# Context stage: stacked key parts for the features, sums two tiles at a time, and the two sequences of a pair in alternation

## The diff under test

The features' three matmuls of 512 columns become four of 256: the high and low parts of 64 key dimensions are stacked on the 128 rows of the contraction, against the weight's high part and then its low part, each repeated on both halves. To write this stack, ScalarE and VectorE handle each key block in two halves of 64 partitions, VectorE writing its result to the other half. The sums of two tiles follow each other, two tiles later than before, with four buffers for the features; the sums' bank is no longer cleared before each sequence, but once ahead of the loop, and the first matmul of each half starts the accumulation. Scores and outputs alternate between the two sequences of a pair at each step.

```diff
-                for k in range(2):
-                    pe.wait_ge(t_in[k], DMA * (n + 1))
-                    for m in range(3):
-                        for c in range(DC):
+                for k in range(2):
+                    pe.wait_ge(t_in[k], DMA * (n + 1))
+                for m in range(3):
+                    for c in range(DC):
+                        for k in range(2):
                             ins = pe.matmul(ps[k * SP:(k + 1) * SP, m, 0:KN], q_pair[:, c, k * SP:(k + 1) * SP],
...
-                for k in range(2):
-                    for t in range(KT):
+                for t in range(KT):
+                    for k in range(2):
                         ins = pe.matmul(ps[k * SP:(k + 1) * SP, 2, 0:D], prob_t[:, t, k * SP:(k + 1) * SP],
...
-                    for y, (k, wt) in enumerate(split(k_parts, wf_parts)):
-                        ins = pe.matmul(ps[0:KP, 4 + m % 3, :], k[:, g, t * KP:(t + 1) * KP], wt[:, :],
-                                        start=(y == 0), stop=(y == 2))
+                    for j in range(2):
+                        for y, wt in enumerate((wf_hi, wf_lo)):
+                            ins = pe.matmul(ps[0:KP, 4 + m % 3, j * FQ:(j + 1) * FQ],
+                                            k_stack[:, 2 * g + j, t * KP:(t + 1) * KP], wt[:, :],
+                                            start=(y == 0), stop=(y == 1))
...
-                                    feat[:, t % 2, p // 4, (p % 4) * P:(p % 4 + 1) * P],
-                                    start=False, stop=False, skip_group_check=True)
+                                    feat[:, t % 4, p // 4, (p % 4) * P:(p % 4 + 1) * P],
+                                    start=(t == 0 and p < 2), stop=False, skip_group_check=True)
...
-                pe.matmul(ps[:, 7, :], zero[0:1, 0:P], zero[0:1, :], start=True, stop=True,
-                          skip_group_check=True)
-                for t in range(KT + 1):
+                for t in range(0, KT + 2, 2):
                     if t < KT:
-                        if t % 2 == 0:
-                            values(b, t)
+                        values(b, t)
                         features(b, t)
-                    if t >= 1:
+                        features(b, t + 1)
+                    if t >= 2:
+                        add_sums(b, t - 2)
                         add_sums(b, t - 1)
...
-                    act.activation(k_hi[:, e // 3, (e % 3) * KN:(e % 3 + 1) * KN], ps[:, 4 + e % 3, 0:KN],
-                                   ACT.Identity, bias=b_k[:, e // 3:e // 3 + 1]).then_inc(k_hi_ready, 1)
+                    for j in range(2):
+                        own = slice(j * SP, (j + 1) * SP)
+                        act.activation(k_stack[own, 2 * (e // 3) + j, (e % 3) * KN:(e % 3 + 1) * KN],
+                                       ps[own, 4 + e % 3, 0:KN], ACT.Identity,
+                                       bias=b_k[own, e // 3:e // 3 + 1]).then_inc(k_hi_ready, 1)
...
-                    dve.wait_ge(k_hi_ready, Z + 6 * b + e + 1)
-                    dve.scalar_tensor_tensor(k_lo[:, e // 3, at], ps[:, 4 + e % 3, 0:KN],
-                                             b_k[:, e // 3:e // 3 + 1], k_hi[:, e // 3, at].bitcast(F32),
-                                             ALU.add, ALU.subtract).then_inc(k_lo_ready, 1)
+                    for j in range(2):
+                        dve.wait_ge(k_hi_ready, Z + 12 * b + 2 * e + j + 1)
+                        own, other = slice(j * SP, (j + 1) * SP), slice((1 - j) * SP, (2 - j) * SP)
+                        ins = dve.scalar_tensor_tensor(k_stack[other, 2 * (e // 3) + j, at], ps[own, 4 + e % 3, 0:KN],
+                                                       b_k[own, e // 3:e // 3 + 1],
+                                                       k_stack[own, 2 * (e // 3) + j, at].bitcast(F32),
+                                                       ALU.add, ALU.subtract)
+                    ins.then_inc(k_lo_ready, 1)
```

More of the change, by code:

```diff
@@ L790 @@
 FG = 512
+FQ = 256
 F32R = mybir.dt.float32r
@@ L825, in memory_attention_and_features @@
         w_v = sb("w_v", [P, DC, D])
-        w_kf = sb("w_kf", [P, FG])
+        w_kf = sb("w_kf", [P, FQ])
         wk_hi, wk_lo = wk_parts = parts("wk", [P, DC, D])
         wv_hi, wv_lo = wv_parts = parts("wv", [P, DC, D])
-        wf_hi, wf_lo = wf_parts = parts("wf", [P, FG])
+        wf_hi, wf_lo = parts("wf", [P, FQ])
         b_k = sb("b_k", [P, 2])
@@ L842, in memory_attention_and_features @@
         prob_t = sb("prob_t", [KP, KT, P])
-        k_hi, k_lo = k_parts = parts("k", [P, 2, LK])
-        feat = sb("feat", [KP, 2, 2, FG])
+        k_stack = sb("k_stack", [P, 4, LK], F32R)
+        feat = sb("feat", [KP, 4, 2, FG])
         v_aug = sb("v_aug", [KP, 2, 2, HP, VW])
@@ L852, in memory_attention_and_features @@
                  "kt_mm", "k_hi_ready", "k_lo_ready", "v_mm", "v_sb",
-                 "feat_mm", "feat_act", "feat_dve", "sum_mm", "sum_sb", "sum_turned", "sum_kept")
+                 "feat_mm", "feat_act", "feat_dve", "sum_mm", "sum_sb", "sum_turned", "sum_kept", "zero_ready")
         (r_in, mask_in, w_hi_ready, w_lo_ready, t_hi_ready, t_lo_ready, q_staged,
@@ L856, in memory_attention_and_features @@
          kt_mm, k_hi_ready, k_lo_ready, v_mm, v_sb,
-         feat_mm, feat_act, feat_dve, sum_mm, sum_sb, sum_turned, sum_kept) = (
+         feat_mm, feat_act, feat_dve, sum_mm, sum_sb, sum_turned, sum_kept, zero_ready) = (
             sem("c_" + n) for n in names)
@@ L912, in scores @@
                     pe.wait_ge(t_in[k], DMA * (n + 1))
-                    for m in range(3):
-                        for c in range(DC):
+                for m in range(3):
+                    for c in range(DC):
+                        for k in range(2):
                             ins = pe.matmul(ps[k * SP:(k + 1) * SP, m, 0:KN], q_pair[:, c, k * SP:(k + 1) * SP],
                                             ctx_t[:, k, c, m * KN:(m + 1) * KN],
-                                            start=(c == 0), stop=(c == DC - 1))
+                                            start=(c == 0), stop=(c == DC - 1), skip_group_check=True)
                 ins.then_inc(score_mm, 1)
@@ L932, in attend @@
                 pe.wait_ge(r_in, 2 * DMA * (n + 1))
-                for k in range(2):
-                    for t in range(KT):
+                for t in range(KT):
+                    for k in range(2):
                         ins = pe.matmul(ps[k * SP:(k + 1) * SP, 2, 0:D], prob_t[:, t, k * SP:(k + 1) * SP],
-                                        ctx_r[:, k, t, :], start=(t == 0), stop=(t == KT - 1))
+                                        ctx_r[:, k, t, :], start=(t == 0), stop=(t == KT - 1),
+                                        skip_group_check=True)
                 ins.then_inc(out_mm, 1)
@@ L1005, in sequence @@
                 pe.wait_ge(sum_sb, Z + b)
-                pe.matmul(ps[:, 7, :], zero[0:1, 0:P], zero[0:1, :], start=True, stop=True,
-                          skip_group_check=True)
-                for t in range(KT + 1):
+                for t in range(0, KT + 2, 2):
                     if t < KT:
-                        if t % 2 == 0:
-                            values(b, t)
+                        values(b, t)
                         features(b, t)
-                    if t >= 1:
+                        features(b, t + 1)
+                    if t >= 2:
+                        add_sums(b, t - 2)
                         add_sums(b, t - 1)
+            pe.wait_ge(zero_ready, 1)
+            pe.matmul(ps[:, 7, :], zero[0:1, 0:P], zero[0:1, :], start=True, stop=True,
+                      skip_group_check=True)
             with pe.Fori(0, PAIRS) as n:
@@ L1052, in sequence @@
                 for t in range(KT):
-                    act.wait_ge(sum_mm, Z + KT * b + t - 1)
+                    act.wait_ge(sum_mm, Z + KT * b + t - 3)
                     act.wait_ge(feat_mm, Z + 2 * (KT * b + t) + 1)
-                    act.activation(feat[:, t % 2, 0, :], ps[0:KP, 4 + (2 * t) % 3, :], ACT.Relu) \
+                    act.activation(feat[:, t % 4, 0, :], ps[0:KP, 4 + (2 * t) % 3, :], ACT.Relu) \
                         .then_inc(feat_act, 1)
@@ L1080, in _ @@
             core.ln_vector(dve, link, k_ln)
-            link(dve.memset(zero[:, :], 0.0))
+            dve.memset(zero[:, :], 0.0).then_inc(zero_ready, 1)
             link(dve.memset(kv_sums[:, :, :, :], 0.0))
@@ L1133, in sequence @@
                     slot = t // 2 % 2
-                    dve.wait_ge(sum_mm, Z + KT * b + t - 1)
+                    dve.wait_ge(sum_mm, Z + KT * b + t - 3)
                     if t % 2 == 0:
@@ L1144, in sequence @@
                     dve.wait_ge(feat_mm, Z + 2 * (KT * b + t) + 2)
-                    dve.tensor_scalar(feat[:, t % 2, 1, :], ps[0:KP, 4 + (2 * t + 1) % 3, :], 0.0, None,
```

(4 more changed lines are left out.)

## What the kernel has to compute

```python
# layer 1: attention over the memory (D = 256, 1500 keys)
scores = einsum('bsd,bmd->bsm', x, ctx) / sqrt(D)
out = einsum('bsm,bmd->bsd', softmax(where(mask, scores, -1e30)), ctx)
# layer 2: 16 heads of 16, 64 features per head
k = heads(ctx @ Wk.T + bk); v = heads(ctx @ Wv.T + bv)
k_prime = relu(einsum('bhnd,fd->bhnf', k, Wkf)) * mask
kv = einsum('bhnf,bhne->bhfe', k_prime, v)
k_sum = sum(k_prime, axis=2)
```

## Baseline

| what | value |
|---|---|
| median of 3 runs | 1911.51 us (1910.09 to 1917.71) |
| span of the profiled execution | 1913.5 us |
| TensorE matmul busy, whole span | 1701.6 us (89%) |
| VectorE, ScalarE busy, whole span | 1004.8 us (53%), 666.6 us (35%) |
| the changed stage, from about 238 to 745 us | TensorE busy 55.8 to 59.5 us of every 60 us between 260 and 740 us |
| clearing matmuls of the sums' bank (L1006) | 16 instructions, 9.0 us busy |
| VectorE's row maximum (L1110) | 1.71 us once per pair, after the third key block |

### Profiler output for the unedited kernel

One profiled execution on the slowest core, in us unless ns is written; L12 is line 12 of the kernel. 1 busy time (PEld: TensorE's weight loads), 2 busy tenths in 40 slices (PEclk: granted clock), 3 DMA queues, 4 the chain that ended last, 5 costly groups with the idle time before them and its releaser, 6 DMA issues. The chain is left out here.

```text
span 1913.5 us, 28262 instructions
## 1 busy us (share of the span) xinstructions
PE 1701.6 (89%) x10518; PEld 1375.9 (72%) x10518; DVE 1004.8 (53%) x1534; ACT 666.6 (35%) x1165; POOL 157.2 (8%) x138
## 2 busy tenths in 40 slices
PE   6777789999999998796874789999999999998998
PEld 3455557677677676685564679999989999876997
DVE  4553453343433435878445755555645655435665
ACT  2343132222322223242331334544444444323443
POOL 2330000000000001517000000000000000000000
PEclk9998889999999998897886899999999999998999
DMA  4110151002111003231101300110110111012331
GB/s 151 50 49 0 47 184 71 32 33 97 37 41 58 2 1 103 68 93 48 32 1 54 98 33 33 42 57 33 54 45 33 53 45 55 1 55 89 109 112 58
DMA packets 27776, 108.00 MB, mean 56 GB/s; under 512 B 5670, under 2 KB 7846, under 8 KB 23142
## 3 DMA queue, kind: packets, MB, share of 16 engines
q1 hardware_dynamic: 24486, 98.24, 15.2%
q0 software_dynamic: 2624, 7.77, 1.4%
q10 hardware_dynamic: 560, 0.46, 0.1%
HBM read 106.00 MB, written 0.46 MB: 56 GB/s over the span
## 5 line engine op out<-in xcount | busy, mean ns | idle before, releaser
L1813 PE MATMUL psum<-a_r_hi,a_p_store 125*128 125x256 f32 x1344 | 259.9, 279 | 4.0 <-issue 3.3
L1813 PEld LDWEIGHTS psum<-a_r_hi,a_p_store 125*128 125x128 f32 x1344 | 216.1, 188 | 10.8 <-issue 3.9
L2087 DVE TENSOR_TENSOR a_p_store<-psum,a_p_store 125x512 fp32r<-125x512 f32 x168 | 116.2, 692 | 162.9 <-ACT a_p_store L1961 162.9
L1961 ACT CAST a_p_store<-psum 125x512 fp32r<-125x512 f32 x168 | 98.6, 587 | 290.6 <-PE psum L1829 290.5
L1813 PE MATMUL psum<-a_r_lo,a_p_store 125*128 125x256 f32 x672 | 186.4, 277 | 0.0
L1055 ACT ACTIVATE c_feat<-psum 125x512 f32<-125x512 f32 x96 | 57.4, 598 | 237.2 <-PE psum L978 237.2
L1790 PE MATMUL psum<-a_t_hi,a_q_hi 128*128 128x500 f32 x336 | 131.5, 447 | 2.9 <-issue 2.9
L1813 PEld LDWEIGHTS psum<-a_r_lo,a_p_store 125*128 125x128 f32 x672 | 126.8, 189 | 6.2
L1145 DVE TENSOR_SCALAR c_feat<-psum 125x512 f32<-125x512 f32 x96 | 66.4, 692 | 108.3 <-PE psum L978 108.3
L2065 DVE TENSOR_REDUCE a_neg_max<-psum 128x1 f32<-128x1500 f32 x56 | 96.4, 1721 | 30.2 <-DVE a_inv L2079 20.9
L2260 PE MATMUL psum<-m_w_hi,m_hid_hi 128*128 128x256 f32 x256 | 81.1, 317 | 29.4 <-DVE m_hid_lo L2420 29.3
(11 more groups left out here) (344 smaller groups left out, 3702.9 us busy)
## 6 DMA issues: line engine op xcount, KB each, us to landing
m_w<-in_m_pack SPq DMA_DIRECT2D x64, 448.0 KB, 3.4
c_ctx_t<-in_ctx_t SPq DMA_DIRECT2D x8, 1500.0 KB, 6.3
c_ctx_r<-in_ctx_r SPq DMA_DIRECT2D x8, 1500.0 KB
a_raw<-in_ctx_t SPq DMA_DIRECT2D x8, 1500.0 KB
a_raw<-in_ctx_r SPq DMA_DIRECT2D x8, 1500.0 KB
a_w<-in_a_w SPq DMA_DIRECT2D x32, 256.0 KB, 2.7
w_o<-in_w_o SPq DMA_DIRECT2D x1, 2048.0 KB, 17.2
f_w<-in_f_w SPq DMA_DIRECT2D x2, 1024.0 KB, 5.9
```

What stands on the lines that cost most here:

```text
L1813: ins = pe.matmul(ps[:, 7, 0:D], p[:, t, :], v[:, t, :], start=(t == 0 and m == 0), stop=(t == KT - 1 and m == 2))
L1961: act.copy(p_hi[:, 4 * u:4 * u + 4, :].rearrange("p t n -> p (t n)"), ps[0:KP, 6, :]).then_inc(p_hi_ready, 1)
L2087: dve.tensor_tensor(p_lo[:, p4, :].rearrange("p t n -> p (t n)"), ps[0:KP, 6, :], p_hi[:, p4, :].rearrange("p t n -> p (t n)").bitcast(F32 ...
```

## Measured

New time over old: 0.9683, so faster.

The changed kernel takes 1849.9 us (median of 4 runs, 1847.36 to 1852.36) against 1911.11 us (4 runs): a ratio of 0.9683, 95% interval 0.9658 to 0.9707, 61.2 us less. The forecast of 1836 us was 14 us too low; the time lies inside the range of 1814 to 1868 us.

The account below looks back on a forecast made before the run. TensorE was taken to set the context stage's time, with VectorE and ScalarE waiting for it. Gains of 43 + 32 + 12 + 8 less 20 of costs gave 75 us off 1911.5, about 1836 us, range 1814 to 1868 us.

Parts of the forecast that it names:

- 95 us of gains: Context stage, TensorE: 43 us from features, 32 from alternation, 12 from sums, 8 from clearings.
- 20 us of waits: Context stage: 17 us of features waiting for VectorE's low parts, 3 us of uncovered splits of the context.
- the clock: TensorE's granted clock, lost through pauses; named only in the slower case, without a size of its own.
- Features: Context stage, 192 groups: four matmuls of 256 columns for three of 512, 0.69 to 0.47 us each, about 43 us off.
- Alternation of scores and outputs between the two sequences: Context stage: two column halves stream at once, bringing both near the sums' rate, 83 to about 51 us, some 32 off.
- 3 us for new waits: Context stage: shorter scores and outputs uncover splits of the context, costing 3 us.
- Sums two at a time and clearing: Context stage: 48 double-length bursts save a third of weight-load waits, 12 us; seven of eight clearings go, 8 us.
- Low parts of the keys on VectorE: Keys: twelve low parts per sequence make features wait, 3 us in even and 1.3 in odd sequences, 17 us in all.
- adverse case: Scores and outputs don't overlap, low parts block longer, pauses lower TensorE's clock: near 1922 us; chance of slower 0.03.

## Looking back

### Why the forecast had the side and the range right, and was 14 us too low

The main cause of the gain: TensorE set the stage's time, and its stream lost 86 us of busy time, of which 64.5 us reached the end of the stage (511.6 to 447.1 us). Putting one part at a time back costs 31.6 us for the alternation, 16.8 us for the stacking and 16.6 us for the sums by two tiles, together 65.0 us. The forecast for the stage was 75 us: 95 us of gains and 20 us of waits. The gains came out as forecast. What it left out is the clock, 6 us, it had 2.8 us too little for waits, and keys and loop turns took 2.2 us longer.

*Features, forecast 43 us off TensorE by four matmuls of 256 columns in place of three of 512: right.* Undoing the stacking cost 16.8 us net. With the 19.1 us that TensorE waited for the stack's low parts and the 6 us of slow clock behind the waits, it is 42 us. Two runs without these waits, one with and one without the stack's matmuls, differ by 42.7 us.

*Alternation of scores and outputs between the two sequences, forecast 32 us: right as a sum.* That scores and outputs would come down to the sums' 0.52 ns a column was read from the profile alone, which showed the sums, alternating between two column halves, at nearly half the others' price. The scores came to 30.1/96/500 = 0.63 ns (slow clock included), the outputs to 21.6/192/256 = 0.44 ns a column; together they lost 31.4 us, but it was luck that one missed upwards and the other downwards. With TensorE's loop written out, and no slow clock behind its turn (1.00 granted), the scores too took 0.44 ns (5.25 us for 24 of 500 columns). That the two halves stream at once was the forecast's reading; the runs show the price: the outputs' 192 matmuls took 21.6 us when alternating and 39.0 us one half after the other, in the kernel before and in the one with the alternation alone undone. The first pair gained nothing, however: from the stage's start to its first key matmul it is 15.8 us before and 15.9 us after, since the scores now wait 4.1 us until both sequences have been loaded and begin 3.7 us later. The forecast had 3 us for new waits behind shorter scores and outputs, but for another reason, the splitting of the context.

*Sums two at a time and clearing, forecast 12 and 8 us: right.* In the kernel with the stacking alone undone, whose features are those of the kernel before, the eight sequences took 304.0 instead of 317.0 us from their first value matmul to the first one behind their sums: 13.0 us for the sums by two tiles. In the changed kernel, undoing that cost 16.6 us, of which 12.6 us were the sums' own busy time. The clearing stood ahead of the values of all eight sequences in the kernel before, 1.05 us each time, 8.4 us in all (start, duration):

```profile
392.41 1.12 PE L1006 MATMUL psum<-c_zero 1*128 1x512 f32 x2
...
393.46 0.38 PE L964 MATMUL psum<-c_wv_hi,c_t_hi 128*125 128x256 f32 x1
```

The one clearing that is left runs while the scores wait for their loads. The forecast took its 12 us as a third of the 32.9 us that the sums' weight loads waited. That reason did not hold: their wait fell by 27.4 us, more than twice what the stream gained. What a burst of sums saved gives back is 0.32 us, by the timelines with one and with two tiles to a burst, 15 us for 48 bursts.

*Low parts of the keys on VectorE, forecast 17 us of waits: 19.1 us.* The reading held in detail: 3 us forecast and 3.25 us measured in a pair's first sequence, where the row maximum stands between the low parts, 1.3 and 1.5 us in the second. With the row maximum moved behind the keys all eight waits were 1.5 us; with half as many instructions for the parts no matmul waited for them.

*The clock, not in the sum: 6 us.* The forecast named it only in its adverse case. Each 3.25 us wait was followed by some 3.4 us at the lower clock (0.51 granted, 0.21 instead of 0.12 us per 256 columns), which costs about 1.5 us; behind the 1.5 us waits there was no such stretch (1.00 granted). Filling the waits with matmuls of 128 rows took the stage to 439.5 us, without a fall, and 5.9 of these 7.6 us lie in the stretches that hold the waits; filling them with matmuls of a single row left it at 447.1 us, with all four falls. So the step that failed is the price of the waits: they were counted at their length alone. With the measured terms the forecast's sum becomes 42 + 31.4 + 13.0 + 8.4 - 19.1 - 3.7 for the waits, - 6 for the clock and - 2.2 for the keys (66.7 to 68.1 us) and the loop's turns (11.9 to 12.7 us): 63.8 us, against 64.5 us in the stage. The kernel's medians differ by 61.2 us; the rest lies in when the stage begins and in what follows it, which vary by more than that from trace to trace.

Moving the row maximum behind the tiles took the stage to 434.5 us, letting the first feature groups wait for their own part alone to 424.7 us (1826.46 us for the kernel), and writing out TensorE's loop to 415.7 us (1812.25 us, 0.9496 of the kernel before).

### What to carry to other kernels

When a change shortens the engine that sets the time and pays with work on another, put both into one schedule: the price is the wait at the hand-over. Work put in front of that wait can be free, as 15 us of clearing were here, but it need not be: moving a third of scores and outputs there gained nothing, since the work that thereby came earlier had to wait in its turn (5.2 us). Count a wait of TensorE that is followed by a low granted clock at its length plus what the slow stretch costs, here 3.25 and about 1.5 us. Look for a cheap operation that only happens to stand in the queue of the producer (here a 1.7 us maximum): moving it gave back 12.6 us.

### What was not expected of the hardware

A stream of matmuls with one row of weights did not hold TensorE's clock: the engine was busy 2.84 us with them, and the granted clock fell to 0.50 (267.6 to 270.7 us), as it did behind the idle wait of 3.25 us (0.51), while with matmuls of 128 rows in the same place it stayed at 1.00 (266 to 276 us). The two fills differ in rows, columns, number format and data (zeros in one), and which of these matters was not tried.

VectorE took 0.74 us for a part of 64 partitions and 500 columns, and 0.74 us in the kernel before for one of 128 partitions (medians of 96 and of 48 instructions): half the partitions saved nothing. The 0.69 us of the forecast is half of two instructions in a row that overlap; six parts in a row took 0.755 us each. The parts of 64 partitions also write to the other half, and what that costs was not tried.

A turn of TensorE's loop cost 5.2 us: 3.5 us idle, and 1.7 us more for the scores at the lower clock behind it (0.83 granted in the ten us from the first score matmul on, 1.00 with the loop written out).
